# VectorE's order in three attention stages: output copy, normalised output, cosine product and sum of squares in other places

### Which function is being tuned?

```python
def _layernorm(x, axis=-1, eps=1e-05):
    m = jnp.mean(x, axis=axis, keepdims=True)
    v = jnp.var(x, axis=axis, keepdims=True)
    return (x - m) / jnp.sqrt(v + eps)
...
def _L1_xattn_ref(tgt, src, tgt_pos, src_pos, Wq, Wkv, Wo, q_norm_w, k_norm_w):
    ...
    q = (tgt @ Wq).reshape(b, n, h, hd).transpose(0, 2, 1, 3)
    kv = (src @ Wkv).reshape(b, m, 2, h, hd)
    k = kv[:, :, 0].transpose(0, 2, 1, 3)
    v = kv[:, :, 1].transpose(0, 2, 1, 3)
    q = rms_norm(q, q_norm_w)   # x * rsqrt(mean(x^2) + eps) * w
    k = rms_norm(k, k_norm_w)
    q = rope(q, tgt_pos)
    k = rope(k, src_pos)
    scores = jnp.einsum('bhnd,bhmd->bhnm', q, k) / hd ** 0.5
    attn = jax.nn.softmax(scores, axis=-1)
    x = jnp.einsum('bhnm,bhmd->bhnd', attn, v)
    x = x.transpose(0, 2, 1, 3).reshape(b, n, h * hd)
    return x @ Wo
...
x = x + _L0_attn_ref(_layernorm(x), ...)   # l0a: rope on q and k, causal mask, biases
x = x + _L0_xattn_ref(_layernorm(x), ctx_1024, ctx_1024, ...)
x = x + _L0_ffn_ref(_layernorm(x), ...)
x = x + _L1_attn_ref(_layernorm(x), ...)   # l1a: window of 64, no biases
x = x + _L1_xattn_ref(_layernorm(x), ctx_1024, fside_BxS2_0, fside_BxS2_0, ...)   # l1x
x = x + _L1_ffn_ref(_layernorm(x), ...)
```

### What was edited?

In all three attentions VectorE multiplies by the cosines after the normalised output (L527, L530) and not before it. In l1x the sum of squares comes straight behind the maximum's parts, and the addition of epsilon goes from GpSimd to VectorE, behind it. In l1a and l1x the copy of the turned output goes from ScalarE to VectorE. In l1x the query projection becomes one plain float32 product of the unsplit weights, so that the low half of the normalised input and VectorE's subtraction for it are gone, with the waits on it. Keys and values of l1x keep their three terms. The diff, cut:

```diff
@@ -145,11 +145,13 @@
         split = isinstance(w_in, tuple)
         rotated = rope is not None or batch_rope is not None
         late = batch_rope is not None
+        x_split = split and not late
+        turn_by_dve = qkv_bias is None
...
         xn = sb("xn", [P, 2, D])
-        xn_t = sb("xn_t", [P, 2, KC, S], F32R if split else F32)
-        if split:
+        xn_t = sb("xn_t", [P, 2, KC, S], F32R if x_split else F32)
+        if x_split:
             xn_low = sb("xn_low", [P, 2, KC, S], F32R)
...
+            mean_sq = sb("mean_sq", [P, 2 * H])
...
@@ -248,34 +251,28 @@
             def project_qk(b, par):
                 pe.wait_ge(xn_t_done, b + 1)
                 waits(pe, qk_t_done if not rotated else squared if late else qk_done, b)
-                if split:
+                if x_split:
                     w_high, w_low = w_in
...
-                                                 start=n == c == 0, stop=n == 2 and c == KC - 1)
-                elif rotated:
+                elif split:
+                    w_high, w_low, w_q = w_in
                     for c in range(KC):
-                        pe.matmul(qk_bank[:, 0:D], xn_t[:, par, c, :], w_in[:, c, 0:D],
+                        pe.matmul(qk_bank[:, 0:D], xn_t[:, par, c, :], w_q[:, c, 0:D],
                                   start=c == 0, stop=c == KC - 1)
-                    pe.wait_ge(c_loaded[par], 8 * (b - par) + 16)
-                    for c in range(KC):
-                        last = pe.matmul(qk_bank[:, D:2 * D], c_t[:, par, c, :], w_in[:, c, D:2 * D],
-                                         start=c == 0, stop=c == KC - 1)
+                    pe.wait_ge(c_high_done, b + 1)
+                    for n, (left, right) in enumerate(((c_high, w_high), (c_high, w_low),
+                                                       (c_low, w_high))):
+                        if n == 2:
+                            pe.wait_ge(c_low_done, b + 1)
+                        for c in range(KC):
+                            last = pe.matmul(qk_bank[:, D:2 * D], left[:, par, c, :],
+                                             right[:, c, D:2 * D],
+                                             start=n == c == 0, stop=n == 2 and c == KC - 1)
                 else:
...
@@ -355,8 +350,6 @@
                 pe.wait_ge(v_done, upto(b + 2))
                 if late:
                     pe.wait_ge(xn_t_done, upto(b + 4))
-                    if split:
-                        pe.wait_ge(xn_low_done, upto(b + 4))
                 pe.transpose(neg_max_p, neg_max_parts[:].rearrange("p g r -> p (g r)").bitcast(F32),
                              k.ident[:]).then_inc(max_p_done, 1)
 
...
+
+            def by_cosines(b, tab):
+                dve.wait_ge(qk_done, b + 1)
+                waits(dve, rot_done, b)
+                cos = tab[:, 0:2 * HD].rearrange("p (a d) -> p a d", a=2)
+                dve.tensor_tensor(by_cos[:].rearrange("p (a h d) -> p a h d", a=2, h=H),
+                                  qk[:].rearrange("p (a h d) -> p a h d", a=2, h=H),
+                                  cos[:, :, None, :].broadcast_to([P, 2, H, HD]),
+                                  ALU.mult).then_inc(cos_done, 1)
 
...
@@ -494,33 +496,20 @@
                 if live(SC):
                     head_max(t - SC, HG - 1)
                     max_parts(t - SC)
-                if live(XN) and split and late:
-                    b = t - XN
-                    dve.wait_ge(xn_t_done, b + 1)
-                    waits(dve, v_p_done, b - 1)
-                    dve.tensor_tensor(xn_low[:, xp, :, :].rearrange("p c t -> p (c t)"), xn_tp,
-                                      xn_t[:, xp, :, :].rearrange("p c t -> p (c t)").bitcast(F32),
-                                      ALU.subtract).then_inc(xn_low_done, 1)
-                if live(PR) and rotated:
+                if live(PR) and rotated and not late:
                     b = t - PR
-                    if not late:
-                        dve.wait_ge(qk_p_done, b + 1)
-                        waits(dve, sin_done, b)
-                        dve.tensor_tensor(qk[:], qk_bank[:], qkv_bias[:, 0:2 * D],
-                                          ALU.add).then_inc(qk_done, 1)
-                    tab = rope if not late else seq(batch_rope, b)
-                    dve.wait_ge(qk_done, b + 1)
-                    waits(dve, rot_done, b)
-                    cos = tab[:, 0:2 * HD].rearrange("p (a d) -> p a d", a=2)
-                    dve.tensor_tensor(by_cos[:].rearrange("p (a h d) -> p a h d", a=2, h=H),
-                                      qk[:].rearrange("p (a h d) -> p a h d", a=2, h=H),
-                                      cos[:, :, None, :].broadcast_to([P, 2, H, HD]),
-                                      ALU.mult).then_inc(cos_done, 1)
-                    if late:
-                        dve.wait_ge(squared, b + 1)
-                        waits(dve, rms_done, b)
-                        dve.tensor_reduce(sum_sq[:], squares[:].rearrange("p (h d) -> p h d", d=HD),
-                                          axis=AX.X, op=ALU.add).then_inc(summed, 1)
+                    dve.wait_ge(qk_p_done, b + 1)
+                    waits(dve, sin_done, b)
+                    dve.tensor_tensor(qk[:], qk_bank[:], qkv_bias[:, 0:2 * D],
+                                      ALU.add).then_inc(qk_done, 1)
+                if live(PR) and late:
+                    b = t - PR
+                    dve.wait_ge(squared, b + 1)
+                    waits(dve, rms_done, b)
+                    dve.tensor_reduce(sum_sq[:], squares[:].rearrange("p (h d) -> p h d", d=HD),
+                                      axis=AX.X, op=ALU.add).then_inc(summed, 1)
+                    dve.wait_ge(summed, b + 1)
+                    dve.tensor_tensor(mean_sq[:], sum_sq[:], k.rms_eps[:], ALU.add).then_inc(rms_eps, 1)
...
@@ -530,7 +519,11 @@
                     dve.tensor_tensor(o_n[:].rearrange("p (h d) -> p h d", d=HD), o_rows[:, :, 0:HD],
                                       share[:, :, None].broadcast_to([P, H, HD]), ALU.mult
                                       ).then_inc(o_n_done, 1)
-                if live(XN) and split and not late:
+                if live(PR) and rotated and not late:
+                    by_cosines(t - PR, rope)
+                if live(PR) and late:
+                    by_cosines(t - PR, seq(batch_rope, t - PR))
+                if live(XN) and x_split:
...
+                if live(PV) and turn_by_dve:
+                    b = t - PV
+                    dve.wait_ge(o_tp_done, b + 1)
+                    waits(dve, out_p_done, b)
+                    dve.tensor_copy(o_t[:].rearrange("p c t -> p (c t)"), o_tp).then_inc(o_t_done, 1)
...
-                if live(PV):
+                if live(PV) and not turn_by_dve:
                     b = t - PV
                     act.wait_ge(o_tp_done, b + 1)
                     waits(act, out_p_done, b)
...
                                            ).then_inc(zeroed, 1)
                 if live(PR) and late:
                     b = t - PR
-                    pool.wait_ge(summed, b + 1)
-                    pool.tensor_tensor(sum_sq[:], sum_sq[:], k.rms_eps[:], ALU.add
-                                       ).then_inc(rms_eps, 1)
                     pool.wait_ge(rms_eps, b + 1)
                     waits(pool, rot_done, b)
-                    pool.tensor_tensor(rms[:], sum_sq[:], k.minus_half[:, 0:2 * H],
+                    pool.tensor_tensor(rms[:], mean_sq[:], k.minus_half[:, 0:2 * H],
                                        ALU.pow).then_inc(rms_done, 1)
...
-            heads_attention(nc, "l1x", x, k, (high["L1_xattn_w_in"], low["L1_xattn_w_in"]),
+            heads_attention(nc, "l1x", x, k, (high["L1_xattn_w_in"], low["L1_xattn_w_in"],
+                                                 w["L1_xattn_w_in"]),
                             w["L1_xattn_w_out"], batch_rope=l1_rope, ctx_t=a["ctx_t"],
```

More of the change, by code:

```diff
@@ L250, in project_qk @@
                 waits(pe, qk_t_done if not rotated else squared if late else qk_done, b)
-                if split:
+                if x_split:
                     w_high, w_low = w_in
-                    width = 2 * D if ctx_t is None else D
                     for n, (left, right) in enumerate(((xn_t, w_high), (xn_t, w_low), (xn_low, w_high))):
@@ L257, in project_qk @@
                         for c in range(KC):
-                            last = pe.matmul(qk_bank[:, 0:width], left[:, par, c, :],
-                                             right[:, c, 0:width],
+                            last = pe.matmul(qk_bank[:], left[:, par, c, :], right[:, c, 0:2 * D],
                                              start=n == c == 0, stop=n == 2 and c == KC - 1)
[L261 to L266, removed]
-                            for c in range(KC):
-                                last = pe.matmul(qk_bank[:, D:2 * D], left[:, par, c, :],
```

(17 more changed lines are left out.)

### Where does the old version spend its time?

How to read it: one execution, slowest core, us unless ns; L and a number is a source line. 1 busy time by engine, 2 the same in 40 slices (tenths; PEclk the granted TensorE clock), 3 DMA queues, 4 the chain that set the end, 5 groups by cost and what they waited for, 6 DMA issues and landing times. The chain is left out here.

```text
span 1605.7 us, 45602 instructions
## 1 busy us (share of the span) xinstructions
PE 1344.8 (84%) x16073; PEld 1051.4 (65%) x16078; DVE 1214.2 (76%) x3021; ACT 716.7 (45%) x1718; POOL 644.9 (40%) x914
## 2 busy tenths in 40 slices
PE   1899999969997999996999999958888888812756
PEld 1677777749995777775777777737777777611323
DVE  4688888736776888885777777747888888576986
ACT  0455555533331111112555555525666666533843
POOL 2577777641112101021000000038888889433026
PEclk9999999979998999998999999958999999955977
DMA  8000000001110000000000000000000000010002
GB/s 284 2 1 0 0 0 0 3 11 31 32 33 1 1 0 0 0 0 1 2 0 0 0 0 1 2 14 15 14 13 13 14 16 11 2 54 0 1 14 92
DMA packets 31921, 27.19 MB, mean 17 GB/s; under 512 B 3032, under 2 KB 30048, under 8 KB 31584
## 3 DMA queue, kind: packets, MB, share of 16 engines
q1 hardware_dynamic: 30528, 25.64, 4.9%
q10 hardware_dynamic: 1312, 0.48, 0.1%
HBM read 21.92 MB, written 4.19 MB: 16 GB/s over the span
## 5 line engine op out<-in xcount | busy, mean ns | idle before, releaser
L698 POOL TENSOR_TENSOR l1x_rms<-l1x_sum_sq,minus_half 128x32 f32<-128x32 f32 x32 | 175.3, 5477 | 2.5
L1025 DVE SCALAR_TENSOR_TENSOR x_all<-l0f_pair,l0f_weight,x_all 128x256 f32 (+1 forms) x256 | 123.3, 482 | 34.2 <-PE l0f_pair L991 27.1
L459 DVE TENSOR_TENSOR l1a_probs_t<-l1a_probs_t,tables 128x512 f32<-128x512 f32 x128 | 85.2, 688 | 51.7 <-ACT l1a_probs_t L586 49.4
L122 POOL TENSOR_TENSOR l1a_var_eps<-l1a_mean_var,eps 128x1 f32<-128x1 f32 x32 | 6.1, 190 | 262.2 <-DVE l1a_mean_var L116 262.2
L688 POOL TENSOR_SCALAR_AFFINE_SELECT l0a_probs_t<-l0a_probs_t 128x512 f32<-128x512 f32 x128 | 95.2, 744 | 0.0
L444 DVE TENSOR_REDUCE l1x_neg_max<-l1x_scores 128x4 f32<-128x512 f32 x128 | 82.2, 684 | 10.2 <-PE l1x_scores L326 9.2
L991 PE MATMUL l0f_pair<-L_experts_high,l0f_xn_high 128*128 128x512 f32 x256 | 89.7, 432 | 0.0
L679 POOL TENSOR_TENSOR l0a_by_sin<-l0a_qk,tables 128x256 f32<-128x256 f32 x64 | 58.2, 929 | 76.8 <-DVE l0a_qk L509 76.8
L444 DVE TENSOR_REDUCE l0a_neg_max<-l0a_scores 128x4 f32<-128x512 f32 x128 | 79.5, 683 | 11.8 <-PE l0a_scores L338 10.3
L122 POOL TENSOR_TENSOR l0f_var_eps<-l0f_mean_var,eps 128x1 f32<-128x1 f32 x32 | 6.1, 189 | 199.1 <-DVE l0f_mean_var L116 199.1
L444 DVE TENSOR_REDUCE l1a_neg_max<-l1a_scores 128x4 f32<-128x512 f32 x128 | 79.5, 683 | 7.9 <-PE l1a_scores L338 7.7
(11 more groups left out here) (346 smaller groups left out, 4011.4 us busy)
## 6 DMA issues: line engine op xcount, KB each, us to landing
l0x_c_t<-in_ctx_t SPq DMA_DIRECT2D x32, 128.0 KB, 2.1
l1x_c_t<-in_ctx_t SPq DMA_DIRECT2D x32, 128.0 KB, 2.1
out<-x_all SPq DMA_DIRECT2D x8, 512.0 KB, 2.9
x_all<-in_x SPq DMA_DIRECT2D x1, 3584.0 KB, 13.2
L_experts_sb<-in_L_experts SPq DMA_DIRECT2D x1, 2048.0 KB, 12.1
L_attn_w_in_sb<-in_L_attn_w_in SPq DMA_DIRECT2D x2, 768.0 KB, 9.5
L_xattn_w_in_sb<-in_L_xattn_w_in SPq DMA_DIRECT2D x2, 768.0 KB, 14.7
l1f_down_raw<-in_w_down SPq DMA_DIRECT2D x1, 704.0 KB, 6.7
```

The lines of the kernel that those rows point to most:

```text
L122: pool.tensor_tensor(n.var_eps[:, par, :], n.mean_var[:, par, 1:2], k.eps[:, 0:1], ALU.add).then_inc(n.eps_added, 1)
L459: dve.tensor_tensor(probs_t[:, g, :, :], probs_t[:, g, :, :], keep[:, None, :].broadcast_to([P, 4, S]), ALU.min).then_inc(zeroed, 1)
L698: pool.tensor_tensor(rms[:], sum_sq[:], k.minus_half[:, 0:2 * H], ALU.pow).then_inc(rms_done, 1)
L1025: dve.scalar_tensor_tensor(seq(x, b), pair_banks[e // 2][:, e % 2 * D:(e % 2 + 1) * D], weight[:, par, e:e + 1], seq(x, b), ALU.mult, ALU. ...
```

### How fast was the old version?

| | us |
|---|---|
| time, median of three runs | 1605.45 |
| the profiled execution's own time; its span | 1607.56; 1605.7 |
| busy over the span: PE, PEld, DVE, ACT, POOL | 1344.8, 1051.4, 1214.2, 716.7, 644.9 |
| in l0a, 60 to 300 us: PE, DVE, ACT, POOL busy of 240; PE clock | 232.96, 205.88, 132.88, 177.72; 1.00 |
| in l1a, 800 to 980 us: the same of 180; PE clock | 173.65, 140.95, 97.62, 14.03; 1.00 |
| in l1x, 1040 to 1280 us: the same of 240; PE clock | 192.68, 179.81, 134.97, 181.56; 0.90 |
| l1x, query projection in three float32r terms, PE busy, 32 sequences | 16.4 + 13.5 + 13.5 |
| l1a, value projection in plain float32, of the same shape, PE busy, 32 sequences | 33.6 |

### What was expected?

The prediction took a loop through GpSimd's power to set the cross-attention's pass, and TensorE to bound the other two attentions. Gains of 13, 8 and 5 us sum to 26 us: 1579 us expected, within 1562 to 1598.

### Did it help?

The edit saved 0.72% of the run time.

The changed kernel took 1592.36 us, median of four runs (1591.38 to 1594.99); the ratio to the kernel before is 0.9928, 95% interval 0.9904 to 0.9952: 11.6 us faster, 7.7 to 15.4. (The plain medians, 1605.28 us of four runs before and 1592.36, lie 12.9 us apart.) That is the side that was forecast, and less than half of the 26 us. The profiled execution's own time was 1594.99 us, its span 1593.1 us against 1605.7.

What follows compares the result with a forecast made beforehand.

Steps and rivals of the forecast that it cites:

- the 26 us: Whole kernel: total predicted gain over the three attentions, giving a forecast time of 1579 us.
- 13 for the cross-attention: L1 cross-attention: predicted gain of 0.4 us a pass, 13 us over 32 sequences.
- 8 for the L1 self-attention: L1 self-attention: ScalarE loses a copy between its exponentials; of the scores' 10.9 us wait for those, 8 us come back.
- 5 for the first attention: First attention: normalised output one cosine product earlier; of TensorE's 8.6 us wait, 5 us come back, rotated queries still awaiting GpSimd.
- l0a and l1a are bound by TensorE: First attention and L1 self-attention: TensorE sets their time; predicted gains there 5 us and 8 us.
- 0.4 us a pass: L1 cross-attention: GpSimd's sine products hold the next power after a gain of about 0.4 us.
- two loops: L1 cross-attention: one loop from GpSimd's power to the next, 9.84 us, sets the pass; a second runs through TensorE.
- The second one: L1 cross-attention, loop through TensorE: its 0.53 us wait goes, but the x addition, waiting 1.31 us, comes little earlier.
- two opposite terms: L1 cross-attention, TensorE's loop: the 0.53 us wait for normalised output goes; the copy behind the cosine product delays the output projection.
- The wait of 0.53 us that was to go: L1 cross-attention: TensorE's wait of 0.53 us for the normalised output was predicted to disappear.
- The query projection as a help: L1 cross-attention: a shorter query projection, four float32 matmuls per sequence, lets GpSimd's sine products start some 0.3 us earlier.
- the first loop: L1 cross-attention: the loop from one GpSimd power to the next, 9.84 us, said to set the pass.

### Why was the prediction right in its direction and wrong in its size?

The main cause of the outcome: in the L1 cross-attention VectorE no longer makes the cosine product between the maximum and the normalised output. The output projection, the x addition and the next maximum hang on that output, so this stretch of VectorE's order is part of the loop that sets the pass. That move alone, made in the kernel before, gave 1593.7 us (ratio 0.9937); undone alone in the changed kernel, it gave 1600.64 us (ratio 0.9988). The 31 passes of that stage, each from one normalised output to the next, sum to 299.4 us before and 291.4 after, to 290.1 with the move alone and to 300.4 with the rest of the change without it.

The forecast of 26 us was 13 for the cross-attention, 8 for the L1 self-attention and 5 for the first attention. The stages gave 8.0, 1.7 and 1.0 us, the last two about what stages without an edit moved. The step that failed is "l0a and l1a are bound by TensorE", by which a wait of TensorE that goes is time that comes back; and in the cross-attention the sum had no term for a collision of two engines in every fourth pass.

Point by point:

- **L1 self-attention, 8 us: the step that failed.** It was "bound by TensorE". The scores' wait went, 10.9 to 2.7 us, and the pass stayed at 9.42 us in the median. With the copy of the turned output back on ScalarE it was 9.42 as well. The pass is a loop: x addition, masks, norm and maxima on VectorE, then turned maximum, scores, values and output projection on TensorE. The copy is not on it. TensorE simply waited elsewhere, for the turned maximum 5.0 us in place of 1.5. With three quarters of two of VectorE's four mask operations left out, the pass fell to 8.91 us; only then was TensorE full (99.49 of 100 us).
- **First attention, 5 us: the same step.** The wait for the normalised output went, 8.6 to 0.8 us, and the median pass fell from 9.06 to 9.00 us; the weighted values wait 4.7 us in place of 1.7, most of it for GpSimd's masks. With three quarters of two of the four mask operations left out on GpSimd, the pass fell to 8.83 us and TensorE was full (120.00 of 120 us).
- **Cross-attention, 0.4 us a pass, 13 us.** The size for a regular pass was nearly right: 9.74 to 9.42 us. What it missed is that every fourth pass takes 10.38 us, and the next 9.64. There the two operations of 16 columns that write the maximum's parts run beside GpSimd's sine products and take 0.73 and 0.64 us in place of 0.17. With the sine products held until the parts are written, that pass takes 9.58 us and the kernel 1583.5 us. So the stage gave 8 us and not 13; with that wait its passes sum to 285.1 us, 14.3 under those before. The collision comes with the copy on VectorE, which lets TensorE and then the sine products start sooner: with the copy back on ScalarE no pass collides, the passes sum to 289.0 us, and the kernel took 1589.29 us.
- **The way it was reasoned.** The prediction named two loops, GpSimd's power and the way through TensorE, and bounded the first by the sine products. The second one set the pass: in the trace of the kernel before, VectorE waited for the power only three times in the whole stage, 6.9 us. Its two opposite terms were seen. The normalised output comes 0.62 us earlier after the maximum's second part (2.36 to 1.74 us in the median of the stage), and the copy on VectorE makes the way from there to the x addition 0.35 us longer (2.67 to 3.02 us). Their difference is most of the 0.32 us. But the 0.4 us is the room that was reckoned for the first loop, so that it came near is in part luck. The wait of 0.53 us that was to go is still 0.31 us in a regular pass.
- **The query projection as a help.** It was counted as shorter by 0.3 us a pass, so that the sine products start earlier. It is not shorter: query and key projection together take TensorE 1.74 us a pass, and 1.68 us before. Made alone in the kernel before, with the low half gone, it cost time, 1611.75 us (ratio 1.0052). Here the first loop does bind: in every second pass VectorE waits 0.82 us for the power, writes the maximum's parts that much later, onto the sine products, and the pass takes 10.64 us.
- **What was told ahead.** The stretch that stood for the cross-attention, 1040 to 1280 us, began before that stage's first norm statistics at 1063.6 us, and its mean clock of 0.90 includes the slow start; from 1180 to 1260 us the granted clock was 1.00, and TensorE, GpSimd and VectorE were busy for 70.0, 68.9 and 67.0 of 80 us, not for 80% at the most. And the cosine product was moved in two attentions, not in three: the L1 self-attention has none. No term of the sum hung on either.

Open remains why the delay of 0.29 us falls on VectorE in every fourth pass; the trace calls it issue and it comes once a turn of the loop. That it uses up the 0.28 us which the sine products otherwise start behind the first part's cast, and so makes the collision, was argued from the times, not tried. Nor was the move of epsilon's addition to VectorE tried alone.

### What carries over to other kernels?

An engine at 97% busy is not a bound until a pass is traced from one operation back to itself: a wait removed from it moves to the next semaphore when another engine's fixed order closes the loop. So follow the loop, and ask of a moved operation first whether it stands between two links of it, and then what else it lets start sooner. And look at the spacing of every pass, not at the mean: here one pass in four was 1 us longer than its neighbours, and one added wait that kept two engines apart brought another 7.5 us, 6.3 of them in these passes.

### What did the runs show of the hardware?

A short VectorE operation can cost four times its length beside a GpSimd operation. In the long pass the sine products ran from 1176.10 to 1177.50 us, two of about 0.7 us; the cast of 16 columns (0.17 us elsewhere) ended at 1176.85, the subtraction after it at 1177.53, each just behind the end of one product. In the kernel before, the cosine product had the same company and took 1.03 us in the mean, against 0.68 for one that stands apart. It goes the other way too: in the kernel before, the cosine product started 0.13 us behind the first sine product and took 1.14 us; with the query projection alone changed, it started 0.05 us ahead of it (1163.88 and 1163.93 us) and kept its 0.69 us, and the two sine products took 1.91 us in place of 1.40. The sum of squares, a reduction, kept its 0.69 us beside the sine products. The Trainium skill, "SBUF — State Buffer", section "Who interferes with whom", states that VectorE and GpSimd share a pair of SBUF ports, that a VectorE operation in a two-port mode, which a cast can enter, contends with GpSimd, and one with two SBUF inputs with a GpSimd operation that reads SBUF, that whoever issues first holds the ports for the whole instruction, and that a reduction never contends on this chip. The trace agrees: cast and subtraction, 0.73 and 0.64 us, were held until a sine product ended, the reduction was not; in which mode the cast ran, no run shows.
